# Four sequences in one planned program in place of a loop over pairs

**Trace summary.** The page is one execution under the profiler, slowest core; times in us unless marked ns, Lnnn a source line. Parts: engine busy times, 40 slices in busy tenths (PEclk is TensorE's granted clock), DMA queues, the critical chain, the costliest instruction groups (busy, mean ns, idle before and its releaser), DMA issues. The chain is left out here.

```text
span 1690.7 us, 23797 instructions
## 1 busy us (share of the span) xinstructions
PE 1481.8 (88%) x8498; PEld 957.7 (57%) x8498; DVE 1007.0 (60%) x3022; ACT 910.3 (54%) x1714; POOL 118.6 (7%) x172
## 2 busy tenths in 40 slices
PE   4667898999999989999947679899999999899996
PEld 3234355556886554558933434454678755444896
DVE  5554676784447878852136447767716587886413
ACT  1124245777656768765311333577765577777542
POOL 1001001000001210000000110010000112000000
PEclk9967867999999989999968787999999999999999
DMA  5441532100001011000006315301000011100000
GB/s 147 115 113 41 157 81 51 24 15 6 1 24 32 17 29 38 15 1 1 1 27 176 79 36 165 88 7 31 8 1 20 10 34 34 34 24 1 1 1 13
DMA packets 52551, 71.74 MB, mean 42 GB/s; under 512 B 13632, under 2 KB 20048, under 8 KB 52432
## 3 DMA queue, kind: packets, MB, share of 16 engines
q1 hardware_dynamic: 52176, 70.19, 16.2%
q0 software_dynamic: 256, 0.00, 0.0%
HBM read 32.42 MB, written 17.83 MB: 30 GB/s over the span
## 5 line engine op out<-in xcount | busy, mean ns | idle before, releaser
L1037 ACT ACTIVATE wide<-ps 128x512 f32<-128x512 f32 (+3 forms) x1024 | 477.3, 521 | 281.1 <-PE ps L915 273.4
L1193 DVE TENSOR_REDUCE nmax<-ps 128x1 f32<-128x512 f32 x512 | 326.0, 683 | 89.1 <-PE ps L898 87.0
L1196 DVE CUSTOM_DVE_ANT_0 ps<-ps,cst 128x128 f32<-128x128 f32 (+3 forms) x512 | 241.3, 513 | 96.3 <-PE ps L898 94.2
L898 PE MATMUL ps<-k_ops,q_lat 96*128 96x512 f32 (+3 forms) x640 | 250.8, 424 | 36.8 <-DMA k_ops<-lat_dram 24.7
L915 PE MATMUL ps<-q_lat,k_ops 128*128 128x512 f32 (+3 forms) x640 | 255.2, 426 | 23.6 <-DMA q_lat<-m_rows 14.6
L1087 ACT ACTIVATE wide<-ps,be_sb 128x512 f32<-128x512 f32 x256 | 169.8, 690 | 160.9 <-PE ps L974 156.7
L933 PE MATMUL ps<-wide,va 128*12 128x512 f32 (+3 forms) x2048 | 235.0, 536 | 15.4 <-POOL wide L798 10.3
L982 PE MATMUL ps<-we_sb,wide 128*128 128x128 f32 x2048 | 238.7, 276 | 1.9 <-ACT wide L1087 1.6
L982 PEld LDWEIGHTS ps<-we_sb,wide 128*128 128x128 f32 x2048 | 234.9, 192 | 9.2 <-ACT wide L1087 6.5
L1314 DVE SCALAR_TENSOR_TENSOR ctxs<-ps,gates,ctxs 128x128 f32<-128x128 f32 x256 | 72.0, 344 | 242.9 <-PE ps L982 242.8
L915 PEld LDWEIGHTS ps<-q_lat,k_ops 128*128 128x128 f32 x640 | 137.3, 222 | 123.9 <-issue 50.7
(11 more groups left out here) (165 smaller groups left out, 1310.6 us busy)
## 6 DMA issues: line engine op xcount, KB each, us to landing
lat_dram<-split_qk SPq DMA_DIRECT2D x64, 256.0 KB, 3.0
k_ops<-lat_dram SPq DMA_DIRECT2D x48, 256.0 KB, 5.3
q_lat<-lat_dram SPq DMA_DIRECT2D x48, 256.0 KB, 5.1
k_all<-split_qk SPq DMA_DIRECT2D x144, 64.0 KB, 2.0
q_x<-split_qk SPq DMA_DIRECT2D x72, 64.0 KB, 2.0
q_lat<-split_qk SPq DMA_DIRECT2D x72, 64.0 KB, 2.0
wide<-L_ffn_We_dram SPq DMA_DIRECT2D x1, 2048.0 KB, 9.9
xs<-L_attn_a_x_dram SPq DMA_DIRECT2D x4, 256.0 KB, 4.1
```

Of the source, the lines that this page charges most:

```text
L898: pe.matmul(bank[:, 0:n], q[:, qt * P:(qt + 1) * P], k[:, 0:n], start=True, stop=True, skip_group_check=True)\
L1037: act.activation(wide[:, slot, j, lo:T], bank_of(*name)[:, lo:T], ACT.Exp, scale=scale).then_inc(st_done, 1)
L1193: dve.tensor_reduce(low, scores, AX.X, ALU.max, negate=True).then_inc(sm_done, 1)
L1196: dve.tensor_tensor_reduce(scores, scores, c("mask_end")[:, T - n:T], -1.0, 3e38, ALU.add, ALU.min, low).then_inc(sm_done, 1)
```

**Starting point.**

| | before |
|---|---|
| time, median of 3 runs | 1681.07 us (1677.59 to 1686.9) |
| profiled execution | 1692.32 us, span 1690.7 us |
| TensorE matmul busy | 1481.8 us (88%) |
| VectorE busy | 1007.0 us (60%) |
| ScalarE busy | 910.3 us (54%) |
| granted TensorE clock, mean | 0.924 |

**Computes.**

```python
x = x + latent_attention(_layernorm(x))   # q, k, v of 8 columns lifted to 32 per head, rotary tables,
                                          # causal softmax over 512 keys, back to 8 columns, projection
x = x + ffn(_layernorm(x))                # see below
x = x + causal_attention(_layernorm(x))   # 8 columns per head, causal softmax, projection
x = x + ffn(_layernorm(x))                # the same weights again

def ffn(x):
    out1 = layernorm(x + attention(x) + bo, ln1)      # no mask, 16 heads of 8
    router_probs = softmax(out1 @ Wr)                 # 8 experts, the best two are kept
    for e in range(8):
        h = gelu(out1 * msk @ We1[e] + be1[e])        # 128 -> 512
        acc = acc + (h @ We2[e] + be2[e]) * gate
    return layernorm(out1 + acc, ln2)
```

**Change tried.** The loop and its two-sequence plan are replaced by one plan of four sequences. Buffers, and the semaphores that belong to one sequence, are chosen by the sequence's parity (`b = s % 2`). A load of `x` and a store of the result become tasks of the transfer queue; the load of sequence s waits for the store of s - 2. The chain of first normalizations (s after the last group of s - 1's latent attention) is kept. The offsets of the plan, now by sequence and layer and by kind of task and layer, and its estimates for transfers have new values. The non-latent queries of odd sequences get a tile of their own in place of a part of `q_lat`. To make room, the value weights have 9 columns instead of 12, and constants used only in the preparation lie in a tile that is used later for something else.

```diff
-VW = 12
-LEAD, GRAIN, SWITCH = 6885, 50, 0
-SOON = {"apply": 721246, "av": 8845, ...
+VW = 9
+LEAD, GRAIN, SWITCH = (-2188684, 38919, -144799, -175772, 28550, -184251, ...), 1, 0
+SOON = {"apply.c": 1033783, "apply.f": -28083, "apply.l": 492708, "av.c": -649083, ...
...
-ISSUE = 667
-LANDED = {"put": 2300, "lift": 2300, "move": 3000, "keys": 2300}
+ISSUE = 500
+LANDED = {"put": 2450, "lift": 2000, "move": 4800, "keys": 1500, "load": 3300, "store": 2000}
...
-        last = [("dve", ("end", s, L - 1))] if L else []
+        last = [("dve", ("end", s, L - 1))] if L else [("sp", ("load", s, 0, 0))]
+        if L == 0:
+            add("sp", ("load", s, 0, 0), ISSUE, ("sp", ("store", s - 2, LAST, 0)) if s > 1 else None)
+            if s:
+                last.append(("dve", ("oT", s - 1, 0, NG - 1)))
...
+    add("sp", ("store", s, LAST, 0), ISSUE, ("dve", ("end", s, LAST)))
...
-        for s in range(2):
-            tasks.update(sequence_tasks(s))
-
-        ns, before = tasks["dve", ("norm", 1, 0)]
-        tasks["dve", ("norm", 1, 0)] = (ns, before + [("dve", ("oT", 0, 0, NG - 1))])
+        for s in range(SEQS):
+            tasks.update(sequence_tasks(s))
...
-                key = (wait // grain, -rank[k] - (lead if name[1] == 0 else 0) - soon.get(what, 0))
+                key = (wait // grain, -rank[k] - lead[len(LAYERS) * name[1] + name[2]] -
+                       soon.get(f"{what}.{LAYERS[name[2]][0]}", 0))
...
-        q_x = sb("q_x", [P, 2, T], F32R)
+        q_x = sb("q_x", [P, 2, 2, T], F32R)
...
-            return q_x[:, g % 2, :] if s == 0 else q_lat[:, g % 2, 0, :]
+            return q_x[:, s % 2, g % 2, :]
...
-        with nc.Fori(0, x.shape[0] // 2) as b:
-            with nc.Block() as block:
...
-                    for s in range(2):
-                        sp.dma_start(xs[:, s], xv[b, s]).then_inc(x_in, 16)
+        with nc.Block() as block:
...
+                    b = s % 2
+                    if what == "load":
+                        if s > 1:
+                            sp.wait_ge(stored[b], 16 * (s // 2))
+                        sp.dma_start(xs[:, b], xv[s]).then_inc(x_in[b], 16)
+                    elif what == "store":
+                        sp.wait_ge(seq_done, count("ends", "end", s, L))
+                        sp.dma_start(ov[s], xs[:, b]).then_inc(stored[b], 16)
```

More of the change, by code:

```diff
@@ L40 @@
 LAYERS = ("latent", "ffn", "causal", "ffn")
+LAST = len(LAYERS) - 1
+SEQS = 4
 PARTS = 3 * 32
@@ L92, in constants @@
     put("neg_half", np.full((P, QT), -0.5, np.float32))
+    kept = n
+    put("own_head", (i[:, None] // HD == np.arange(H)[None, :]).astype(np.float32))
     put("eye_rot", np.concatenate([i32, rot_t], 1))
@@ L255, with tasks_of @@
                "routes": ("dve", ("rt",)), "tops": ("dve", ("top",)), "gates": ("dve", ("gate",)),
-               "exps": ("act", ("rt", "top"))}
+               "exps": ("act", ("rt", "top")), "ends": ("dve", ("end",))}
     BANKS = 8
     SLOTS = 3
-    def __init__(self, lead=LEAD, grain=GRAIN, switch=SWITCH, soon=SOON):
-        tasks = {}
-        for s in range(2):
-            tasks.update(sequence_tasks(s))
-        ns, before = tasks["dve", ("norm", 1, 0)]
-        tasks["dve", ("norm", 1, 0)] = (ns, before + [("dve", ("oT", 0, 0, NG - 1))])
[L268 to L273, removed]
+    READER = {"misc": "dve", "scores": "act", "smax": "dve"}
+    @classmethod
+    def tasks_of(cls):
+        tasks = {}
+        for s in range(SEQS):
+            tasks.update(sequence_tasks(s))
+        for (eng, name), (ns, before) in list(tasks.items()):
+            ring = next((r for r, members in cls.RINGS.items() if name[0] in members), None)
+            if eng == "pe" and ring:
+                more = [x for x in tasks[cls.READER[ring], name][1] if x[1][0] != name[0]]
+                tasks[eng, name] = (ns, before + more)
+        return tasks
+    def __init__(self, lead=LEAD, grain=GRAIN, switch=SWITCH, soon=SOON):
+        tasks = self.tasks_of()
         after = {k: [] for k in tasks}
@@ L343, in __init__ @@
                 filled[self.bank[name]] = (ring, name) if ring else ("copies", (*name[:4], 0))
-            if ring and eng == reader[ring]:
+            if ring and eng == self.READER[ring]:
                 self.n_read[ring][name] = len(self.n_read[ring])
@@ L349, in __init__ @@
                 banks.append((end[k] + LATENCY[eng], self.bank["zT", *name[1:]]))
-            elif ring and eng == reader[ring] and what != "zT":
+            elif ring and eng == self.READER[ring] and what != "zT":
                 banks.append((end[k] + LATENCY[eng], self.bank[name]))
@@ L354, in __init__ @@
                     if count == "copies" and name[4] or count == "stats" and what != "norm" and \
-                            LAYERS[name[2]] != "ffn":
+                            LAYERS[name[2]] != "ffn" or count == "ends" and name[2] != LAST:
                         continue
@@ L411, in hybrid_kernel @@
         bias_lat = sb("bias_lat", [P, P])
-        rows = sb("rows", [P, 6, P])
+        rows = sb("rows", [P, 5, P])
         wr_sb = sb("wr_sb", [P, E])
@@ L493, in _ @@
                 load(sp, small[0:LAT, 32:64], wqk.rearrange("o l -> l o"), loaded)
-                load(sp, rows[:, 5, :], every_partition(cprojb, P), loaded)
+                load(sp, cproj_bias, every_partition(cprojb, P), loaded)
                 sp.dma_start(we1_raw, we1.rearrange("e d f -> d e f")).then_inc(we1_in, 16)
@@ L600, in _ @@
                 dve.wait_ge(prep_pe, 6)
-                step(dve.tensor_tensor(bias_lat[:], ps[:, 1, 0:P], rows[:, 5, :], ALU.add))
+                step(dve.tensor_tensor(bias_lat[:], ps[:, 1, 0:P], cproj_bias, ALU.add))
             @block.tensor
@@ L644, in _ @@
                 pe.matmul(ps[:, 1, 0:P], tmp[:, 3, :], w_o[:, 0, :], start=False, stop=True).then_inc(prep_pe, 1)
-        x_in = sem("x_in")
+        x_in = [sem(f"x_in{b}") for b in range(2)]
         misc_full = sem("misc_full")
@@ L675, in hybrid_kernel @@
         seq_done = sem("seq_done")
-        stored = sem("stored")
-        turn_sems = [x_in, misc_full, misc_done, st_full, st_done, sm_full, sm_done, av_done, o_copied,
+        stored = [sem(f"stored{b}") for b in range(2)]
+        turn_sems = [*x_in, misc_full, misc_done, st_full, st_done, sm_full, sm_done, av_done, o_copied,
                      highs, *moved[0], *moved[1], *lat_put[0], *lat_put[1], *keys_in, masked, *shifted, normed, cut, folded, z_ready, z_high, z_low, logits, exped,
                      gdiff, gated, var_ready,
[L680 to L684, removed]
+                     rstd_ready, dve_step, seq_done, *stored]
+        xv = x.rearrange("s (t p) d -> s p t d", p=P)
+        ov = out.rearrange("s (t p) d -> s p t d", p=P)
         count, read = PLAN.count, PLAN.read
@@ L700, in n_moved @@
         def n_moved(s, L, g):
-            before = sum(6 if kind == "latent" else 3 for kind in LAYERS[:L]) * (NG // 2)
+            each = [6 if kind == "latent" else 3 for kind in LAYERS]
+            before = (s // 2 * sum(each) + sum(each[:L])) * (NG // 2)
             return before + (g // 2 + 1) * (6 if LAYERS[L] == "latent" else 3)
         def z_part(s, L, n):
-            return split_qk[:, s, 0, n, :]
+            return split_qk[:, s % 2, 0, n, :]
         def keys(s, L, g, j):
-            return k_ops[:, s, g % 2, j, :]
+            return k_ops[:, s % 2, g % 2, j, :]
         def newly():
@@ L723, in newly, with _ @@
             return new
-        with nc.Fori(0, x.shape[0] // 2) as b:
-            with nc.Block() as block:
-                @block.sync
-                def _(sp):
-                    for s in range(2):
-                        sp.dma_start(xs[:, s], xv[b, s]).then_inc(x_in, 16)
[L732 to L745, removed]
+        with nc.Block() as block:
+            @block.sync
+            def _(sp):
+                for name in PLAN.order["sp"]:
+                    what, s, L, g = name[:4]
+                    b = s % 2
[6 more added lines that the diff above has]
+                        sp.dma_start(ov[s], xs[:, b]).then_inc(stored[b], 16)
+                    elif what == "put":
+                        m = name[4]
+                        sp.wait_ge(misc_done, read("misc", ("m2q", "m2k")[m], s, L, g))
+                        for low in range(2):
+                            sp.dma_start(lat_dram[s, g, m, low], split_qk[:, b, m, low, :].bitcast(F32))\
+                                .then_inc(lat_put[b][m], 16)
+                    elif what == "move":
+                        m = name[4]
+                        if g >= 2:
+                            sp.wait_ge(st_full, count("scores", "st", s, L, g - 2, 0, GH - 1))
+                        if LAYERS[L] == "latent":
+                            sp.wait_ge(lat_put[b][m], 32 * (NG * (s // 2) + g + 1))
+                        else:
+                            sp.wait_ge(misc_done, read("misc", "pq", s, L))
```

(180 more changed lines are left out.)

899 lines of the change are left out of this document (421 added, 478 removed).

**Outcome.** Change in run time: -4.3%.

| | before | after |
|---|---|---|
| time, median of 4 runs | 1680.44 us | 1611.79 us |
| ratio to before | | 0.957 (95% interval 0.954 to 0.960) |
| span of the profiled execution | 1690.7 us | 1609.3 us |
| TensorE matmul busy | 1481.8 us | 1442.7 us |
| TensorE idle (span less busy) | 208.9 us | 166.6 us |

One of the four executions of the changed kernel took 7357.64 us, for a reason that no trace shows; it counts as slow and is left out of the ratio.

The account below looks back on a forecast made before the run. TensorE was taken as the bound wherever two sequences are in flight; around the turn, 67 us idle plus 39 us of clock made 106 us, of which about 93 us were counted: 1681 - 93 = 1588 us, range 1540 to 1640.

Parts of the forecast that it names:

- TensorE is the bound while two sequences are in flight: Stretch before the loop's turn: TensorE busy all 50 us at full clock, VectorE and ScalarE 11 and 20 us.
- the turn of the loop is what can be won: At the turn TensorE waits 22.3 us in one piece, then the latent stage runs nearly alone; 106 us can be won.
- 39 us of clock and 67 us of idle time around the turn: From 850 to 1100 us: TensorE idle for 67 us, its busy time 39 us more than at full clock.
- 85 to 90% of those 106 us: Share of the time at the turn counted as won by the change: about 93 us.
- the end of the second's expert layer: Place beside which the third sequence's latent stage may run, so that 106 us can be won.
- the coupling by parity, the shared latent queries and the one transfer queue: Limits on drift: loads wait for the store two sequences before, latent queries share a tile, one queue issues transfers in order.
- the start stays: The start of the first two sequences was expected to stay as it was.
- The tail: End of the kernel: 11 us without a matmul, expected to stay.
- The strongest way to end slower: Latent transfers and waits in shared queues block the other sequence's dense work: some 130 us back, 1718 us; slower 0.06.

**Why the prediction came out as it did.**

Predicted were 1588 us, a gain of 93 us, in a range of 1540 to 1640 us; measured were 1611.79 us, a gain of 69 us.

The main cause of the 69 us is work of sequence 2 that runs beside the end of sequence 1, here called the crossing. With the changed kernel's own lists parted by pair, so that nothing crosses, the kernel took 1.013 times the time of before, with the crossing 0.957 times. On a before of 1687.73 us, that of the chip on which the parted kernel ran, this is 1706.4 and 1615 us (1611 to 1620 by the interval of the ratio): in this order the crossing is worth about 91 us.

The sum, on the same footing, from kernels that each go one step further:

| step | time | difference |
|---|---|---|
| kernel before | 1687.7 us | |
| same order, loop gone with the barriers and clears at its turn, new tiles | 1676.1 us | -12 us |
| new order, nothing crosses | 1706.4 us | +30 us |
| new order, work crosses (the change; 0.957 x 1687.7) | 1615 us | -91 us |

Point by point:

- That TensorE is the bound while two sequences are in flight, and that the turn of the loop is what can be won, held. In the 167 us in which sequence 2's latent stage runs beside sequence 1's last block, TensorE is busy for 159 us. Over the whole span its busy and idle time fell by 39 and 42 us with the same 8498 matmuls; the prediction had counted 39 us of clock and 67 us of idle time around the turn, 106 us together. That 39 stands twice is chance: the measured one is of the whole span and holds part of the 12 us by which the profiled execution of before lay above its median, the other is of 850 to 1100 us alone and was to be won in part. The low clock came with the thin work there: 0.84 from 700 to 1100 us in the kernel with parted lists, 0.94 in the changed one. At the turn of the kernel before, from 864 to 880 us, there was no matmul (the zero behind 16.00 below), and the granted clock was 0.50 (third number from the end), the 1.2 GHz level. The Trainium skill, "TensorE: Matmul & The Clock Gate", Part 1, describes two clocks, 1.2 and 2.4 GHz, and the engine's own idle time as what takes it to the lower; the trace agrees.

```profile
864.00:880.00 16.00, 0.00 (x0) 0.00 (x0) 2.50 (x15) 1.28 (x1) 1.01 (x1) 0.50 0.19 54
```

- The step that failed is the one that took 85 to 90% of those 106 us as won, 93 us: the gain was 69 us, 65%. It put no price on the order of the first pair and laid the third sequence's latent stage beside "the end of the second's expert layer". In the old order there is hardly such a place: sequences 0 and 1 were stored within 14 us of each other, and a parity's buffers come free only with the store. The new plan makes the place by ending sequence 0 some 167 us ahead of sequence 1, and with nothing beside it this order takes 30 us more than the old one. Of these, 26 us are seen as idle TensorE while sequence 1 ends alone in the kernel with parted lists. The crossing fills that time and a part of the hole at the turn, 91 us together. With the 12 us of the loop's removal the sum is 91 + 12 - 30 = 73 us, where the two medians give 69 us.
- More of the hole remains than was expected. From 850 to 1100 us, the stretch in which the 106 us were counted, TensorE of the changed kernel is idle for 29 us, and its busy time holds, by the prediction's own working, some 14 us more than at full clock (busy time times what the granted clock lacks of it, window by window): 43 us are left where 13 were to be. This is the start of sequence 3. Sequence 2's latent stage ends together with sequence 1, so sequences 2 and 3 both begin a block with a normalization, and TensorE waits 5.4 us for the rows of both; from 900 to 1000 us it is idle for 20 us, with the clock at 0.93 and 0.76. The prediction named the coupling by parity, the shared latent queries and the one transfer queue as limits and allowed 13 us for all of them. Which of them, or the kept chain of first normalizations, holds sequence 3 back was not tried.
- That the start stays held only roughly: in the first 300 us TensorE does 1161 matmuls where it did 992, and from 300 to 800 us 2835 where it did 2883. The tail is the same: no matmul in the last 11 us of either kernel.
- The strongest way to end slower, transfers of the latent stage that block the other sequence's work in order, did not come: the wait for keys by way of DRAM fell from 24.7 to 8.9 us, that for the lifted maxima went from 14.6 to 15.8 us. Its price of 130 us is also not worked out by what it names: 6.9 us is the total of three waits and 5.7 us the longest of them, and sixteen groups at 5.7 us would be 91 us.
- A way to end slower that the prediction did not name lies close by. With the four sequences free to cross but the old offsets and transfer estimates, the kernel took 1694.6 us, 0.7% more than before, though its first two sequences ended 153 us apart and sequence 2 ran beside sequence 1. With the same offsets and the pairs held apart it took 1741.5 us. So the crossing was worth 47 us there too, but the order that the new plan makes of the old offsets had lost more. With the old lists themselves, done twice in a straight program, the kernel took 1676.1 us, 0.994 times the time of before, where the newly planned order with the pairs held apart took 1.036 times. In that order the first pair's list of TensorE came out 29 places from the old one on average, and the second pair's load was issued 53 us later than with the old lists. How much of the new order's quality is due to the new offsets by layer and how much to the new transfer estimates was not tried.

The nine columns of the value weights in place of twelve and the moved constants were not tried by themselves; together with the loop's removal and the new tile for queries they make the 12 us.

**What to carry to other kernels.**

When a loop's turn leaves the busiest engine empty, ask before pricing the overlap whether the order of the work inside the turn leaves a place to overlap with: two streams that end together have hardly any, and the order that spreads them cost 30 us here while nothing filled the place. Interleaving the latent stage with the dense end of another sequence was worth 91 us in the order that was made for it, and 47 us in the one planned anew with the old offsets, which all the same ended 0.7% behind the kernel before. The Trainium skill, "Perfetto Trace Analysis", section Optimization Strategy, says that a kernel whose most contended engine changes over time may gain by interleaving its stages. The trace agrees as to the gain, but here TensorE was the busiest engine in both stages: in the thin one, from 950 to 1000 us of the kernel before, it was busy for 34 us and VectorE for 23. Offsets of a list scheduler belong to one exact plan. To undo a part of a planned change, keep the order of tasks and edit the lists: the old lists, done twice in a straight program, gave 0.994 of the time of before, and the old offsets in a plan of four sequences with the pairs held apart gave 1.036, though neither lets work cross.

**What the runs showed of the hardware.**

The loop itself was cheap. Between the end of the issue of the last store and the next load lay 6 us with the loop's landing wait, barriers and semaphore clears, and none in the straight program of the same order. The whole kernel became 12 us shorter, for one turn and with the new tiles. What the profile's two instruction queues moved was about the same for both forms, 1.15 and 0.40 MB with the loop, 1.13 and 0.39 MB without.
